# Which groups' C products GpSimd makes: (0, 2, 3, 5) in place of (0, 2, 4, 5)

### What does this kernel compute?

```python
# e: 1024 channels, n: 16 states, 4 sequences of 1024 tokens
dts = softplus(einsum('blr,re->ble', dt, W_dt) + b_dt)
A = -exp(A_log)
dA = exp(dts[..., None] * A)                              # decay
dBu = dts[..., None] * Bm[:, :, None, :] * hs[..., None]  # input term
def step(state, inp):
    a, bu, c = inp
    state = a * state + bu                                # scan
    y = einsum('ben,bn->be', state, c)                    # C product, sum over n
    return state, y
y = (scan_out + hidden * D) * silu(gate)
out = einsum('bel,eh->blh', y, W_out)
# then layernorm and residual, the experts (32, top 4) with a shared expert, layernorm and residual
```

### Which lines change?

The tuple that names the groups whose product GpSimd makes is (0, 2, 3, 5) where it was (0, 2, 4, 5). VectorE makes those of 1, 4, 6 and 7 where it made 1, 3, 6 and 7. All counts of the semaphores follow from it.

```diff
-POOL_GROUPS = [(0, 2, 4, 5)] * ET
+POOL_GROUPS = [(0, 2, 3, 5)] * ET
```

### What did one profiled run look like?

The page is one execution under the profiler, slowest core; times in us unless marked ns, Lnnn a source line. Parts: engine busy times, 40 slices in busy tenths (PEclk is TensorE's granted clock), DMA queues, the critical chain, the costliest instruction groups (busy, mean ns, idle before and its releaser), DMA issues. The chain is left out here.

```text
span 3041.5 us, 27992 instructions
## 1 busy us (share of the span) xinstructions
PE 2700.2 (89%) x6880; PEld 1244.5 (41%) x6880; DVE 2175.4 (72%) x2766; ACT 1458.0 (48%) x2543; POOL 2187.1 (72%) x1270
## 2 busy tenths in 40 slices
PE   7578988988988898898889889987779998999998
PEld 3233333333433333343333334333345555666443
DVE  2489888988878898897898889899624331222666
ACT  3346655755655575565556656655321111221433
POOL 0499988989988898998889999999704443000774
PEclk9799999999999999999999999998878999999999
DMA  3422501131140113114011311300044232887542
GB/s 117 156 100 80 198 25 52 32 133 45 49 141 25 52 32 133 47 47 141 32 46 32 132 56 42 122 31 25 4 188 177 98 115 91 272 270 241 180 128 84
DMA packets 130506, 301.81 MB, mean 99 GB/s; under 512 B 22849, under 2 KB 23105, under 8 KB 125857
## 3 DMA queue, kind: packets, MB, share of 16 engines
q1 hardware_dynamic: 96928, 243.61, 23.9%
q0 software_dynamic: 25088, 39.59, 3.8%
q10 hardware_dynamic: 8320, 16.78, 1.5%
HBM read 243.05 MB, written 101.19 MB: 113 GB/s over the span
## 5 line engine op out<-in xcount | busy, mean ns | idle before, releaser
L453 POOL TENSOR_TENSOR h_buf<-dtu,b_bc 128x1024 f32<-128x1024 f32 x512 | 1196.3, 2358 | 17.4 <-POOL dtu L443 7.7
L810 PE MATMUL y_p<-h_buf,ident 128*128 128x512 f32 x2048 | 1007.3, 625 | 97.6 <-POOL h_buf L466 93.4
L635 ACT ACTIVATE a_p<-dts,par 128x512 f32<-128x512 f32 x1024 | 662.9, 681 | 699.7 <-DVE h_buf L967 502.1
L810 PEld LDWEIGHTS y_p<-h_buf,ident 128*128 128x128 f32 x2048 | 398.7, 200 | 638.4 <-issue 453.9
L466 POOL TENSOR_TENSOR h_buf<-h_buf,c_bc 128x1024 f32<-128x1024 f32 x256 | 603.4, 2357 | 74.8 <-DVE h_buf L956 64.5
L956 DVE TENSOR_TENSOR_SCAN a_p<-a_p,state,h_buf 128x512 f32<-128x512 f32 x256 | 314.4, 1274 | 45.0 <-ACT a_p L635 36.8
L956 DVE TENSOR_TENSOR_SCAN h_buf<-a_p,state,h_buf 128x512 f32<-128x512 f32 x256 | 311.7, 1266 | 30.9 <-POOL h_buf L453 18.0
L956 DVE TENSOR_TENSOR_SCAN a_p<-a_p,h_buf 128x512 f32<-128x512 f32 x256 | 299.1, 1214 | 46.8 <-ACT a_p L635 41.5
L967 DVE TENSOR_TENSOR h_buf<-a_p,c_bc 128x1024 f32<-128x1024 f32 x256 | 311.7, 1217 | 3.3
L956 DVE TENSOR_TENSOR_SCAN h_buf<-a_p,h_buf 128x512 f32<-128x512 f32 x256 | 295.9, 1204 | 21.9 <-POOL h_buf L453 14.2
L750 PE MATMUL hid_p<-xnt,wp 128*128 128x512 f32 x512 | 255.1, 625 | 58.4 <-DVE edge L930 33.0
(11 more groups left out here) (165 smaller groups left out, 3147.0 us busy)
## 6 DMA issues: line engine op xcount, KB each, us to landing
b_bc<-bc_scratch SPq DMA_DIRECT2D x64, 512.0 KB, 6.9
c_bc<-bc_scratch SPq DMA_DIRECT2D x64, 512.0 KB, 6.8
we<-in_wexp SPq DMA_DIRECT2D x32, 1024.0 KB, 7.1
wp<-in_wpack SPq DMA_DIRECT2D x66, 256.0 KB, 2.7
wg<-in_wgate SPq DMA_DIRECT2D x64, 256.0 KB, 2.7
xe_scratch<-xft ACTq DMA_DIRECT2D x8, 2048.0 KB, 7.5
xe<-xe_scratch SPq DMA_DIRECT2D x32, 512.0 KB, 4.0
ye_scratch<-yo POOLq DMA_DIRECT2D x32, 512.0 KB, 7.4
```

The lines of the kernel that those rows point to most:

```text
L453: nc.gpsimd.tensor_tensor(h_buf[:, g % RING], dtu[:, e % 2, :].unsqueeze(1).to_broadcast((P, GN, CH)), b_bc[:, g * GN:(g + 1) * GN, :], AL ...
L635: nc.scalar.activation(bank_of(g, k), dts[:, e % 2, :], ACT.Exp, scale=a_neg[:, e, n:n + 1]).then_inc(a_exp, 1)
L810: mm = nc.tensor.matmul(y_p[:], ident[:], h_buf[:, g % RING, k, :], start=False, stop=(g == NG - 1 and k == GN - 1))
```

### How fast was the old version?

| what | value |
|---|---|
| median of three runs | 3041.68 us |
| the profiled execution, time and span | 3043.11 us, 3041.5 us |
| busy over the span: TensorE, VectorE, GpSimd, ScalarE | 2700.2, 2175.4, 2187.1, 1458.0 us |
| input terms on GpSimd (L453), 512 | 2358 ns each |
| C products on GpSimd (L466), 256 | 2357 ns each |
| C products on VectorE (L967), 256 | 1217 ns each |
| scans on VectorE (L956), 1024 | 1204 to 1274 ns each |
| matmuls of the sum over states (L810), 2048 | 625 ns each |

### What happened to the run time?

Run time went down by 1.4%.

The kernel takes 3002.57 us after the change, the median of four runs (3001.5 to 3004.38), against 3043.35 us before in the same comparison. The ratio is 0.9864, with a 95% interval of 0.9845 to 0.9883: 1.4% faster, by 41 us. The profiled execution spans 2999.9 us, where that of before spans 3041.5. The first C product of GpSimd starts at 109.1 us and the last at 2141.5 us; before, they started at 110.7 and 2180.7 us (not at 164.1 and 2176.1 us: those are the first and the last that start in the stretch of 160 to 2180 us). So 39 us are won up to the last C product, and about 2 us behind it.

The account below looks back on a forecast made before the run. With TensorE, VectorE and GpSimd nearly full, GpSimd and VectorE in turn set the tile step of about 33 us. Winning 1.2 us in about 28 of 64 tiles, 34 us, gave 3008 us, between 2965 and 3050.

Parts of the forecast that it names:

- The wait that was named: Scans: VectorE waiting for ScalarE's decays, 2.33 us in the tile read, 75.7 us in 44 pieces; not all comes back.
- The decay of group 5 was to start about 1.3 us sooner: ScalarE, scans: with group 3 on GpSimd and its scan writing SBUF, this decay starts about 1.3 us sooner.
- The decay of group 6 was to wait for VectorE's product of group 4 but hide behind the scan of group 5: ScalarE, scans: a new wait for VectorE's product, with the scan of group 5 to hide behind; no size of its own.
- In a tile in which GpSimd has no gaps nothing was to be won: GpSimd: group 6's input term comes 2.36 us later, ready just when the scan starts today; gain nothing.
- named as a danger: VectorE waits for group 6's input term; together with TensorE's wait 0.5 us a tile, 32 us, giving 3074 us.
- The sum, 1.2 us in about 28 of 64 tiles or 34 us: Tiles where GpSimd has gaps: 1.2 us won in each, about 28 of 64 tiles, 34 us in all.
- TensorE was named only as a danger: TensorE's sum of group 3 waits for GpSimd; together with VectorE's input-term wait 0.5 us a tile, 32 us, 3074 us.

### Why was the prediction right, and where its sum was off?

**The forecast.** 3008 us, 34 us less than before, between 2965 and 3050, faster with a chance of 0.70. It took 3002.57 us where the kernel before took 3043.35: 41 us or 1.4% faster (ratio 0.9864, interval 0.9845 to 0.9883). The wait that was named is the one that fell most. That the sum came within 7 us is in part luck, as shown below.

**The main cause: ScalarE's decay of group 5 is released sooner, and with it softplus and the decay of group 6 behind it.** Before, VectorE made the C product of group 3 out of the PSUM banks that the decay of group 5 needs. In the tile read closely, ScalarE idled 4.78 us for them, ran the two decays, softplus and the normalisation in their order, and VectorE idled 2.33 us for the decay of group 6. With group 3 given to GpSimd its scans write SBUF and the banks are free when each ends. Softplus put one group earlier, in the kernel before and with nothing else changed, took 3010.67 us against 3042.94: 32 us of gain, with the pauses ahead of group 6 for ScalarE down from 68.0 to 26.9 us. The changed kernel with that decay held until 1.2 us after the scans of group 3 took 3035.98 us: 33 of the 41 us lost again, with 65.3 us of those pauses. And softplus earlier on top of the change took 3005.68 us, no gain, so both work on the same wait.

**Why the scans of GpSimd's groups write SBUF.** The Trainium skill, "Trainium Kernel Development and Optimization", Key Constraints, says that GpSimd cannot access PSUM. The traces agree as far as they go: its input terms and products read and write h_buf, b_bc, c_bc, dts, hs and dtu, which the kernel has in SBUF, and none of them touches a_p, which is in PSUM. No run here lets it try. Choosing the engine of a product so also chooses whether PSUM is held after the scan.

**A repeated gap as a sign of held buffers.** The Trainium skill, "Perfetto Trace Analysis", Optimization Strategy, says that the same gap repeating on an engine that should be full can mean too little SBUF or PSUM for the next tile. The trace agrees: of VectorE's pauses for ScalarE's decays before, 44 in number and up to 2.6 us long, 38 stand ahead of group 6, and with the PSUM banks of group 3 released one product of 1.22 us sooner they fell from 68.0 to 19.0 us. Softplus one group earlier took them to 26.9 us with the banks held as long as before, so the number of banks was not the only way out.

**The decay of group 5 was to start about 1.3 us sooner: too small.** I counted only the product and the copy of the state. But the two decays of group 5 used to be released together, and are now released one by one, each behind one scan of group 3. Before, they ended 2.66 us after the scans of group 3 (at 1249.44 us, the scans ending at 1246.78), after the change 0.73 us: 1.93 us sooner, and the same in the median of 64 tiles. In this tile that is the difference between the 2.33 us that VectorE idled there and the 0.39 us that remain.

**The decay of group 6 was to wait for VectorE's product of group 4 but hide behind the scan of group 5: mostly right.** ScalarE idled 16.8 us for that product ahead of the decay of group 6, in 16 pieces of up to 2.9 us, where it had not waited for one before. What VectorE still waits for ScalarE ahead of the scan of group 6 is 19.0 us.

**In a tile in which GpSimd has no gaps nothing was to be won, as its input term of group 6, now 2.36 us later, would be ready just in time: right for the tiles that are full.** These last 29.2 us (30.2 us in the chunks where GpSimd also copies the state) before and after. But where GpSimd isn't full the later input term costs: VectorE waits for it 35.5 us in all, 22 times, ahead of group 6, which I had named as a danger, without a term of its own in the sum. With GpSimd's product of group 3 moved behind that input term the wait went away, but the kernel took 3062.12 us, and TensorE then waited 156.3 us for GpSimd's products in place of 81.0. The wait is the price of a product that TensorE needs.

**The sum, 1.2 us in about 28 of 64 tiles or 34 us: near, and partly by luck.** Neither the 28 nor the 1.2 us was worked out from a row. 36 tiles became shorter by more than 0.2 us, by 1.26 us each or 45.3 us in all, and 8 became longer, by 7.6 us in all; 7 of these are the last tile of a chunk, for which I had no term. So the count was too low, and losses were left out that made up for it in part. The tiles also differ: in the second chunk of a pair the tile of index 4 went from 37.27 to 34.29 us, that of index 2 from 35.37 to 33.09, that of index 5 not at all.

**TensorE was named only as a danger, and its earlier output projection goes with a part of the gain.** I wrote that its sum of group 3 would wait for GpSimd and could make the kernel 32 us slower. The wait did grow, from 56.6 to 81.0 us. But GpSimd's third product now comes after one input term and not after two, so TensorE can add up that group sooner and reach the end of the output projection sooner. VectorE's normalisation waits 9.8 us for it where it waited 28.1. With the decay of group 5 held, the changed order of GpSimd and TensorE was left with a gain of 7 us (3042.94 to 3035.98). With the end of the output projection put ahead of the sum of group 4, and the old groups, the kernel took 3028.02 us: 15 us by itself. With softplus earlier as well it took 3002.02 us, 39 us in place of the 47 of a plain sum, so the two overlap. How the 41 us of the change divide between them can't be told to the microsecond; the decay's part is 32 to 33, by the two experiments that gave and took it. That the rest is TensorE's order, less what the late input term costs, is my reading and was not tested apart.

### What carries over to other kernels?

When a short operation is moved to another engine, ask which buffer it held and what stands in the queue behind the one who waits for that buffer. Here the moved product takes 1.22 us on an engine that stays as busy as before, and most of the gain came from an engine busy for under half of the span (ScalarE, 48%), because its in-order queue passed a wait on to softplus and to the decay after it. If a repeated wait ends at such a queue, try the order of the queue first: filling the idle time with the work that stands behind it gave 32 of the 41 us without moving any product.

### What did the runs show that was not expected?

A place in an order can cost more than the product in it. Putting one GpSimd product of 2.36 us behind one input term of 2.36 us made the kernel 60 us slower (3002.57 to 3062.12 us). TensorE, which adds the groups up in order, waited for it, though VectorE's pauses ahead of its scans became shorter with it, 105.8 us in all in place of 115.8.

The last two matmuls of an output projection, put one group earlier on TensorE, gave 15 us (3042.94 to 3028.02), though the engine they run on isn't full in these stretches (224.68 us of 250) and its own work doesn't change.
